# Score and row-maximum matmuls of an attention stage as four column strips, in an unrolled tensor program

## What was changed

Each matmul for scores and each for row maxima becomes four, each with 32 of the 128 weight columns and the same moving operand, writing 32 of the 128 partitions of the same bank; the semaphore is raised by the last of the four. The offsets into the stacks are now Python integers, and the loop over passes in the tensor program is written out, all 64 passes. The programs of the other engines keep their loops. QUAD is 4, VW is 32.

```diff
--- before.py
+++ after.py
@@ -989,10 +989,13 @@
 
                 pair, piece = divmod(place - (place > TURN), KP)
                 j, tile = divmod(pair, TT)
+                qat = at + j * SEQ + tile * P
+                kat = slot + j * SEQ + piece * CH
                 wait(pe, freed_s, bank_free(n, place))
-                pe.matmul(bank_of(place), q_stack[0:SR, bass.ds(at + (j * SEQ + tile * P), P)],
-                          k_stack[0:SR, bass.ds(slot + (j * SEQ + piece * CH), CH)],
-                          start=True, stop=True).then_inc(user_s, 1)
+                for c in range(QUAD):
+                    last = pe.matmul(bank_of(place)[VW * c:VW * (c + 1), :], q_stack[0:SR, qat + VW * c:qat + VW * (c + 1)],
+                                     k_stack[0:SR, kat:kat + CH], start=True, stop=True)
+                last.then_inc(user_s, 1)
 
             def turn(n):
 
@@ -1016,8 +1019,6 @@
                 if isinstance(n, int) and n == PASSES:
                     return [(n, TURN, None, None)] if first <= TURN < end else []
                 slot, at = slot_of(n), slot_of(n) + (n % QC) * CH
-                if not isinstance(n, int):
-                    slot, at = pe.snap(slot), pe.snap(at)
                 return [(n, place, slot, at) for place in range(first, end) if place != TURN or not (isinstance(n, int) and n == 0)]
 
             def users(todo, count):
@@ -1040,14 +1041,17 @@
                 if isinstance(m, int) and m == 0:
                     pe.wait_ge(ones_s, 1)
                 pe.wait_ge(rows_s, (m + 1) * ROWS)
-                kslot = pe.snap(slot_of(m)) if not isinstance(m, int) else slot_of(m)
-                qat = pe.snap(kslot + (m % QC) * CH) if not isinstance(m, int) else kslot + (m % QC) * CH
+                kslot = slot_of(m)
+                qslot = kslot + (m % QC) * CH
 
                 def scores(kb, half):
 
                     for j in (2 * half, 2 * half + 1):
-                        last = pe.matmul(banks[:, j, :], k_stack[:, bass.ds(kslot + (j * SEQ + kb * P), P)],
-                                         q_stack[:, bass.ds(qat + j * SEQ, CH)], start=True, stop=True)
+                        kat = kslot + j * SEQ + kb * P
+                        qat = qslot + j * SEQ
+                        for c in range(QUAD):
+                            last = pe.matmul(banks[VW * c:VW * (c + 1), j, :], k_stack[:, kat + VW * c:kat + VW * (c + 1)],
+                                             q_stack[:, qat:qat + CH], start=True, stop=True)
                     last.then_inc(score_s, 1)
 
                 for kb in range(KB):
@@ -1067,13 +1071,8 @@
                 users(todo, 1)
             users(places(0, 0, NU), NU)
             users(places(1, 0, AHEAD), NU)
-            step(0)
-            step(1)
-            with pe.Fori(1, (PASSES - 2) // 2) as half:
-                for part in range(2):
-                    step(2 * half + part)
-            step(PASSES - 2)
-            step(PASSES - 1)
+            for m in range(PASSES):
+                step(m)
             pe.wait_ge(exp_s, 2 * PASSES * KB)
             add_values(PASSES - 1, KB - 1)
```

## What the kernel has to compute

```python
x = x + 0.5 * ffn(layernorm(x))
x = x + attn(layernorm(x))
x = x + 0.5 * ffn(layernorm(x))

def attn(x):                                # B, L, D = 4, 2048, 256; H, Hd = 16, 16
    q, k, v = rope(proj(Wq, bq)), rope(proj(Wk, bk)), proj(Wv, bv)
    scores = einsum('bhqd,bhkd->bhqk', q, k) * Hd ** -0.5
    ctx = einsum('bhqk,bhkd->bhqd', softmax(scores), v)
    return merge_heads(ctx) @ Wo.T + bo
```

## Where the time went without the edit

| what | value |
|---|---|
| time, median of 3 runs | 4316.43 us (4314.46 to 4317.36) |
| the profiled execution, from its first to its last instruction | 4315.3 us |
| PE (TensorE matmul) busy | 4105.1 us (95%), 23,552 matmuls |
| PEld (TensorE weight load) busy | 1868.9 us (43%), 23,552 loads |
| DVE (VectorE) busy | 3511.1 us (81%) |
| ACT (ScalarE) busy | 2585.6 us (60%) |
| POOL (GpSimd) busy | 567.8 us (13%) |
| mean granted TensorE clock | 0.980 of full speed |
| matmuls with the values in the attention stage | 810.7 us to 3763.9 us |

### Profiler output for the unedited kernel

How to read it: one execution, slowest core, us unless ns; L and a number is a source line. 1 busy time by engine, 2 the same in 40 slices (tenths; PEclk the granted TensorE clock), 3 DMA queues, 4 the chain that set the end, 5 groups by cost and what they waited for, 6 DMA issues and landing times. The chain is left out here.

```text
span 4315.3 us, 82614 instructions
## 1 busy us (share of the span) xinstructions
PE 4105.1 (95%) x23552; PEld 1868.9 (43%) x23552; DVE 3511.1 (81%) x6453; ACT 2585.6 (60%) x3018; POOL 567.8 (13%) x971
## 2 busy tenths in 40 slices
PE   7999994999999999999999999999999999889999
PEld 6778773222222222222222222222222222278888
DVE  6888884988888888888888888888888888367676
ACT  4444441366666666666666666666666666644454
POOL 3666665000000000000000000000000000011111
PEclk9999996799999999999999999999999999999999
DMA  3232325133023030321303023030311000011111
GB/s 100 93 111 97 105 95 108 18 47 44 23 29 44 8 44 5 46 33 16 46 5 44 15 37 44 8 44 5 47 27 22 17 5 15 25 64 63 63 68 40
DMA packets 159829, 190.98 MB, mean 44 GB/s; under 512 B 22305, under 2 KB 122273, under 8 KB 159777
## 3 DMA queue, kind: packets, MB, share of 16 engines
q1 hardware_dynamic: 159776, 190.31, 20.3%
HBM read 113.98 MB, written 75.50 MB: 44 GB/s over the span
## 5 line engine op out<-in xcount | busy, mean ns | idle before, releaser
L1124 DVE TENSOR_REDUCE b_maxes<-b_banks 128x1 f32<-128x512 f32 x4096 | 2557.0, 684 | 424.3 <-PE b_banks L993 409.8
L1097 ACT ACTIVATE b_probs<-b_banks 128x1024 f32<-128x1024 f32 x2048 | 1984.9, 1021 | 1014.9 <-PE b_banks L1049 1014.6
L993 PE MATMUL b_banks<-b_k_stack,b_q_stack 96*128 (+1 forms) x4096 | 1424.5, 387 | 72.9 <-DMA b_k_stack<-qk_dram 40.0
L1049 PE MATMUL b_banks<-b_q_stack,b_k_stack 99*128 (+1 forms) x4096 | 1222.1, 379 | 0.8 <-ACT b_probs L1097 0.2
L1010 PE MATMUL b_banks<-b_probs,b_v 128*32 128x512 f32 x8192 | 1091.7, 605 | 0.6 <-ACT b_probs L1097 0.6
L993 PEld LDWEIGHTS b_banks<-b_k_stack,b_q_stack 96*128 (+1 forms) x4096 | 319.8, 97 | 1258.5 <-DVE b_maxes L1124 690.7
L1049 PEld LDWEIGHTS b_banks<-b_q_stack,b_k_stack 99*128 (+1 forms) x4096 | 398.5, 98 | 491.2 <-ACT b_probs L1097 25.8
L974 POOL TENSOR_TENSOR b_shift_parts<-b_shift,b_one 128x16 bf16<-128x16 f32 x64 | 14.2, 221 | 2881.8 <-DVE b_shift L1127 2881.8
L1010 PEld LDWEIGHTS b_banks<-b_probs,b_v 128*32 128x32 f32 x8192 | 161.2, 108 | 420.2 <-issue 418.2
L192 PE MATMUL a_banks<-w_w_hi,a_hT_hi 128*128 128x256 f32 x512 | 148.0, 289 | 4.4 <-DVE a_hT_lo L320 4.1
L192 PE MATMUL c_banks<-w_w_hi,c_hT_hi 128*128 128x256 f32 x512 | 145.6, 284 | 2.1 <-issue 2.1
(11 more groups left out here) (171 smaller groups left out, 4181.6 us busy)
## 6 DMA issues: line engine op xcount, KB each, us to landing
qk_dram<-a_parts SPq DMA_DIRECT2D x16, 1536.0 KB, 5.9
b_q_stack<-qk_dram SPq DMA_DIRECT2D x96, 256.0 KB, 13.3
b_k_stack<-qk_dram SPq DMA_DIRECT2D x96, 256.0 KB, 15.0
v_dram<-a_v_sb SPq DMA_DIRECT2D x16, 1024.0 KB, 4.3
b_v<-v_dram SPq DMA_DIRECT2D x64, 256.0 KB, 3.2
ctx_dram<-b_ctx_sb SPq DMA_DIRECT2D x64, 256.0 KB, 2.4
c_raw<-ctx_dram SPq DMA_DIRECT2D x16, 1024.0 KB, 5.0
b_q_stack<-b_shift_t SPq DMA_DIRECT2D x768, 1.0 KB
```

Source lines behind the costliest of these rows:

```text
L993: pe.matmul(bank_of(place), q_stack[0:SR, bass.ds(at + (j * SEQ + tile * P), P)], k_stack[0:SR, bass.ds(slot + (j * SEQ + piece * CH), CH) ...
L1049: last = pe.matmul(banks[:, j, :], k_stack[:, bass.ds(kslot + (j * SEQ + kb * P), P)], q_stack[:, bass.ds(qat + j * SEQ, CH)], start=True, ...
L1097: act.activation(probs[:, kb % 2, 2 * half:2 * half + 2, :], banks[:, 2 * half:2 * half + 2, :], ACT.Exp, scale=SCORE_SCALE).then_inc(exp_ ...
L1124: dve.reduce_max(maxes[:, pair, piece:piece + 1], bank_of(place), axis=X).then_inc(freed_s, 1)
```

## Expected

The prediction took TensorE to bound the attention stage: 0.22 us saved per key block, cut to 0.17 us by VectorE, is 175 us over 1,024 key blocks, giving 4,140 us, range 4,055 to 4,380.

## Measured

Faster: a run takes 3.3% less time than it did.

The changed kernel takes 4176.45 us (median of 4 runs, 4171.99 to 4177.74) against 4316.77 us (4314.46 to 4317.36) beside it: a ratio of 0.9671, 95% interval 0.9658 to 0.9685, 140 us less.

What follows compares the result with a forecast made beforehand.

Steps and rivals of the forecast that it cites:

- the sum: Per key block 2.83 - 0.22 = 2.61 us, less VectorE's take-back: 0.17 us counted, 175 us over 1,024 key blocks.
- TensorE sets the pace of the attention stage: Attention stage: TensorE is busy 395 of 400 us, VectorE 346 and ScalarE 271.
- its gaps at the values: Around the value matmuls: entering and leaving strips costs an estimated 0.10 + 0.12 = 0.22 us per key block.
- Four strips run side by side: Score and maxima matmuls: four strips should cost no more than the full-width one, as the value matmuls do.
- their weight loads hide: Key block: the 24 added weight loads should hide.
- the reason given: For the added loads hiding: the eight weight loads of the values take 0.16 us together and hide.
- the warning of a slower kernel: TensorE instruction starts: at 40 ns each, a key block takes 3.2 us and the kernel about 4,700 us; slower 0.28.
- VectorE, at 2.50 us per key block: Key block: VectorE's four maxima, 4 x 0.625 us, take some gain back, leaving 0.17 us of 0.22.
- The strongest way to slower: TensorE cannot start 80 instructions in 2.6 us, or unrolled code is fetched too slowly: about 4,700 us; slower 0.28.

## Review

### Why the prediction was right, and which of its steps was wrong

The change makes the kernel 140 us faster, from 4316.8 to 4176.5 us; 4,140 us was forecast. The main cause is the one that was named: TensorE no longer changes between full-width and strip matmuls, which takes a key block (128 keys against 512 queries of four heads) from 2.83 to 2.60 us. Two effects that the sum didn't have, one for and one against, and one that it had and that did not come, made up the rest.

1. *TensorE sets the pace of the attention stage, and its gaps at the values are the cost of changing width, 0.22 us per key block.* Right. A key block went from 2.83 to 2.60 us: the gap ahead of the value matmuls from 0.31 to 0.22 us, and their hold on the engine from 1.00 to 0.86 us, 0.09 + 0.14 us where 0.10 + 0.12 was estimated. With the program unrolled but the matmuls left in full width, the block stayed at 2.83 us and the kernel at 4293.4 us; strips on top of that, with the loads spread out, gave 4074.4 us. These 219 us are 0.214 us for each of the 1,024 key blocks, a little under 0.23, as the first bursts of loads in the stage stayed and two of them still stop TensorE, for 5.1 us each. The test in the other direction settles it: with only the maxima in strips, the width changes four times per key block instead of twice, each change shows 0.10 to 0.11 us, and the kernel takes 4468.3 us, slower than before the change. The Trainium skill, "TensorEngine Tiling (Array Packing)", Key Properties, says that a change of tiling mode drains the engine. These gaps agree; whether a drain fills them, or the weight load of the next step, no run separates.

2. *Four strips run side by side and cost no more than one full-width matmul; their weight loads hide, as those of the values did.* Right for the changed kernel, but the reason given was a misreading. Products of four strips start 0.22 us apart, as the full-width ones did, and 80 instructions start in 2.60 us, 32.5 ns each; the 40 ns at which the warning of a slower kernel was priced stands in no run. The loads of the values did not hide in the kernel before: at both changes of width a load started within 0.01 us of its matmul and took about 0.10 us, as long as the extra gap. Within one width, in every kernel here, the load starts some 0.21 us ahead of its matmul, beside the step before. That is so for the added loads and now for the values too, so they do hide.

3. *VectorE, at 2.50 us per key block, takes 0.05 us of each block back, some 50 us.* Wrong, and this is the step of the sum that failed. TensorE waited 7.5 us in 2,300 us for VectorE, never longer than 0.2 us. With the loads spread out, VectorE is busy 380 of 400 us and TensorE 398, and the key block still takes 2.61 us.

4. *The strongest way to slower: the unrolled program is not fetched fast enough.* It was priced as a steady lack that either happens or doesn't. It happened in bursts. Code comes in packets of 16 KB, which the profile counts on the same 16 DMA engines as the data. The quiet spacing is 8.4 us, and that is enough. Once in four passes 12 loads of 256 KB are given out at once and keep all DMA engines busy for over 20 us. The next packet then started 16.1 us after the one before, and TensorE stood still for 4.2 us, on no semaphore, in the middle of a product. The granted clock then fell to its lower level for a while (mean 0.66 over 5 us). All 16 such stops from 1100 to 3400 us ended 1.4 to 1.9 us after a late packet had landed. Such passes took 48 to 54 us instead of 42.2; of the 98 us that 12 of them lost, 63 us were standing still and an estimated 34 us the lower clock. With the bytes of those loads left out the kernel took 4070.4 us; with the same bytes given out one transfer at a time, 4074.4 us. The burst thus costs 4176.5 - 4074.4 = 102 us, nearly half of what the strips bring. Neither part does it alone: in all three unrolled kernels with the bursts a packet came up to 10 or 11 us late, but the one in full width takes a packet every 22.7 us and the one with only the maxima in strips every 13.8 us, and neither shows such a wait. The Trainium skill, "Runtime: NRT & Kernel Launch", Instruction fetch mechanics, says that code streams in 16 KiB blocks over a DMA queue of the engine's own and that crossing a block is mostly hidden. The packets' size and the quiet passes agree with it, the passes with loads don't.

5. *Not in the forecast: unrolling gains by itself.* The unrolled kernel with full-width matmuls took 25 us less than the kernel before (ratio 0.994, interval 0.9923 to 0.9957): no gap at the turn of the loop (0.4 us every two passes), and a shorter wait for VectorE at the change of passes (0.17 us, not 0.38).

Measured parts: -25 (unrolling) -219 (no changes of width) +102 (code behind the loads) = -142 us, against the measured -140. The forecast had -225 +50 = -175. The 33 us between the two sums are a loss of 102 instead of 50 us, from late code and not from VectorE, and 6 us less from the changes of width, against 25 us won by unrolling: the total came close in part because the misses offset each other.

What stays open: whether a change of width costs by a drain or by a weight load that isn't ahead, how the DMA engines choose between the queue of code and that of data, and why TensorE goes on only 1.4 to 1.9 us after the late packet has landed.

### What to carry to other kernels

If one matmul of an inner loop must run in column strips, price the way in and out of them from the gaps in the timeline, and put its neighbours in strips too, all of them: with half of them converted this kernel was slower than with none. The strips came with static addresses here, and thus a long program; a program that streams its code competes with bulk loads, so give large loads out one at a time over the spare passes. A wait for "issue" without a semaphore, in a stretch where the DMA share is 1.0, is the sign to look for, and the start times of the code packets confirm it.

### What the runs showed of the hardware that was not expected

- A late code packet stops TensorE for up to 6.3 us, although the packets of 16 KB come only every 8.4 us and take 0.9 to 1.9 us each: a queue of code that uses under 1% of the DMA engines' time can still be the one that limits.
- The stop costs more than its length: the granted clock falls to half speed afterwards, and after a stop of 4.2 us the next eight value matmuls took 2.31 us instead of 1.03.
- Going from bf16 to float32 in strips costs TensorE nothing that the timeline shows (0.22 us between products, as within one type).
- The weights of the next matmul are loaded ahead only within one width: there the load starts some 0.21 us before its matmul, and at a change of width together with it (within 0.004 us, as a median, in the kernel before and in the one with only the maxima in strips).
- A loop over two passes needs no code at all once it runs: the kernel before received no code packet from 1000 to 3400 us, and the unrolled one 273.
